# The last image's halves in one woven body, with weight sets and banks of their own for the last unit of experts

**Profile.** How to read it: one execution, slowest core, us unless ns; L and a number is a source line. 1 busy time by engine, 2 the same in 40 slices (tenths; PEclk the granted TensorE clock), 3 DMA queues, 4 the chain that set the end, 5 groups by cost and what they waited for, 6 DMA issues and landing times.

```text
span 4738.7 us, 57761 instructions
## 1 busy us (share of the span) xinstructions
PE 3969.3 (84%) x20178; PEld 2730.7 (58%) x20178; DVE 4160.9 (88%) x5173; ACT 3082.4 (65%) x7523; POOL 940.8 (20%) x580
## 2 busy tenths in 40 slices
PE   5756648989889998988989998989889998768787
PEld 3636434676557754676557755676557755544554
DVE  1099999999999999999999999999999999999421
ACT  4536526777668856777668856777568856455562
POOL 2327000341006300351005400341005300000000
PEclk8878869999999999999999999999999999888898
DMA  4323101232023311232013211232023210000001
GB/s 139 102 56 116 29 0 31 73 95 60 19 58 101 86 33 32 76 93 59 19 51 107 83 36 26 75 96 62 20 56 103 86 28 19 18 21 24 28 28 32
DMA packets 227492, 269.67 MB, mean 57 GB/s; under 512 B 27900, under 2 KB 189956, under 8 KB 227076
## 3 DMA queue, kind: packets, MB, share of 16 engines
q0 software_dynamic: 46080, 151.03, 11.0%
q1 hardware_dynamic: 181124, 114.95, 8.6%
HBM read 242.54 MB, written 23.34 MB: 56 GB/s over the span
## 4 chain that ended last, share of the span: by engine, by line
DVE 48%; PE 34%; issue 7%; ACT 4%; DMA 4%; POOL 3%; SPq 1%; DVEq 0%; POOLq 0%; ACTq 0%
PE bank L597 9%; DVE srt_b L846 4%; DVE srt_b L830 4%; DVE srt_a L791 3%; DVE srt_a L793 3%; PE bank L1610 3%; PE bank L1605 3%; DMA gath<-quads,idx 3%; PE bank L1590 3%; POOL gath L758 3%; DVE srt_a L868 3%; DVE srt_b L793 3%; DVE srt_a L858 3%; DVE srt_a L866 2%; DVE act L1690 2%
## 5 line engine op out<-in xcount | busy, mean ns | idle before, releaser
L758 POOL DMA_INDIRECT gath<-quads,idx x576 | 940.6, 1633 | 2844.3 <-DVE idx L722 1942.4
L597 PE MATMUL bank<-diag,gath 128*128 128x128 f32 x4608 | 610.9, 296 | 149.4 <-DMA gath<-quads,idx 149.3
L639 ACT ACTIVATE diag<-ident,w 128x128 f32<-128x128 f32 x2304 | 703.4, 394 | 27.3 <-DVE w L737 27.2
L597 PEld LDWEIGHTS bank<-diag,gath 128*128 128x128 f32 x4608 | 594.7, 211 | 187.9 <-DMA gath<-quads,idx 165.9
L1590 PEld LDWEIGHTS bank<-e2w,act 128*128 128x128 f32 (+1 forms) x3072 | 426.7, 205 | 172.3 <-issue 169.3
L1610 PE MATMUL bank<-gated_u,e2w 128*128 128x512 f32 (+1 forms) x768 | 434.9, 650 | 91.3 <-DVE act L1690 88.7
L1605 PE MATMUL bank<-mu_t,e2w 128*128 128x512 f32 (+1 forms) x768 | 432.6, 647 | 73.9 <-DMA e2w<-moe_w_t 54.0
L1690 DVE TENSOR_TENSOR act<-act,bank 128x512 f32<-128x512 f32 (+1 forms) x384 | 261.0, 680 | 196.4 <-PE bank L1610 163.1
L1590 PE MATMUL bank<-e2w,act 128*128 128x128 f32 (+1 forms) x3072 | 428.7, 288 | 1.5 <-DVE act L1690 1.5
L830 DVE TENSOR_TENSOR srt_b<-srt_a 128x1024 f32<-128x1024 f32 (+3 forms) x208 | 370.8, 1783 | 2.8
L1658 ACT ACTIVATE act<-bank 128x512 f32<-128x512 f32 (+1 forms) x384 | 228.5, 595 | 207.0 <-PE bank L1605 202.8
(11 more groups left out here) (339 smaller groups left out, 8101.5 us busy)
## 6 DMA issues: line engine op xcount, KB each, us to landing
e2w<-moe_w_t SPq DMA_DIRECT2D x256, 170.5 KB
quads<-xn_tok SPq DMA_DIRECT2D x128, 128.0 KB, 2.5
e1w<-L_ffn_w SPq DMA_DIRECT2D x256, 64.0 KB
e2w<-moe_w_t SPq DMA_DIRECT2D x256, 64.0 KB
gath<-quads,idx POOLq DMA_INDIRECT x576
e2w<-moe_w_t SPq DMA_DIRECT2D x128, 42.5 KB
x_tok<-x SPq DMA_DIRECT2D x8, 512.0 KB, 4.0
out<-tm SPq DMA_DIRECT2D x16, 256.0 KB, 2.5
```

Of the source, the lines that this page charges most:

```text
L597: ins = T.matmul(FB[q % 2][:, k * P:(k + 1) * P], gath[:, g % 2, k, s * C:(s + 1) * C], diag[:, g % 2, 4 * k + s], start=(s == 0), stop=(s ...
L639: ins = SC.activation(diag[:, g % 2, n], ident[:], ACT.Copy, scale=w[:, n:n + 1])
L758: pool.indirect_dma_start(gath[:, g % 2, k], None, quads, bass.IndirectOffsetOnAxis(idx[:, TG * g + k:TG * g + k + 1], 0)).then_inc(sem["g ...
```

**Old kernel.**

- time, median of 3 runs: 4748.96 us (4736.45 to 4749.79)
- the profiled execution's own time: 4740.47 us
- span of the profile: 4738.7 us
- TensorE (PE) busy: 3969.3 us, 84%
- VectorE (DVE) busy: 4160.9 us, 88%
- ScalarE (ACT) busy: 3082.4 us, 65%
- GpSimd (POOL) busy: 940.8 us, 20%
- DMA queues q0 and q1, share of 16 engines: 11.0% and 8.6%

**Task.**

```python
x = x + deformable_conv(gn(x))                 # 9 taps, gathers at learned offsets
x = x + nonlocal(gn(x))                        # corr = x3 @ x3.T / c; sort each row of 1024; take 128 ranks
t = to_tokens(x)
t = t + attn(ln(t))                            # windows of 4, 16 and 32 keys, plus a residual
t = t + moe1(ln(t))                            # 8 experts, 128x128 each, gelu, top 2 by gates
t = t + mamba2(ln(t))                          # 8 heads of 32, conv of 4, a scan over the tokens
t = t + moe2(ln(t))                            # 8 experts, h = silu(x@w1) * (x@w3), 341 wide, y = h@w2
```

**Modification.** The drain body is gone: its work joins the late body, so that C of the last half and M of the last image's halves stand in the same woven strings as the last sort. For the last unit of M alone, each of the eight experts has a place for its weights in the buffers of the sort (`srt_a`, `srt_b`, `corr`) with a semaphore of its own, asked for once the last ranks are written, and four banks in turn in place of two. In all bodies, the weights of an expert of M come packed in one transfer in place of five, those of moe1 in one in place of two, and the latter are asked for by ScalarE in its own strand in place of SyncE. The order strings of all bodies but the fill are new (their contents are left out below).

```diff
-        def sp_C(sp, i, h):
-            for e in range(E8):
...
-                sp.dma_start(e1w[:, e % E1_SLOTS, 0], A["L2_ffn_w1"][e]).then_inc(sem["e1_in%d" % (e % E1_SLOTS)], 16)
-                sp.dma_start(e1w[:, e % E1_SLOTS, 1], A["L2_ffn_w2"][e]).then_inc(sem["e1_in%d" % (e % E1_SLOTS)], 16)
-                yield
+        def fetch_e1(act, e):
+
+            act.dma_start(e1w[:, e % E1_SLOTS].rearrange("p a c -> p (a c)"), A["moe1_w_t"][e]).then_inc(
+                sem["e1_in%d" % (e % E1_SLOTS)], 16)
...
         def act_C(act, i, h):
+            act.wait_ge(sem["y1_ps"], unit("y1_ps", i, h, 0))
+            settle(act)
+            for e in range(E1_SLOTS):
+                fetch_e1(act, e)
+            yield
...
                 ins.then_inc(sem["gy"], 1)
+                if e + E1_SLOTS < E8:
+                    fetch_e1(act, e + E1_SLOTS)
...
+        def last_unit(i, h):
+            return isinstance(i, int) and i == IMGS - 1 and h == 1
+
+        def experts_w(i, h, e):
+
+            if not last_unit(i, h):
+                return e2w[:, e % 2]
+            size = 2 * HID + 3 * C
+            home = (srt_a, srt_b, corr)[e // 3][:].rearrange("p g n -> p (g n)")
+            return home[:, e % 3 * size:(e % 3 + 1) * size]
+
+        def wide_banks(i, h):
+
+            return (FB[0], FB[1], MB[0], MB[1]) if last_unit(i, h) else (MB[0], MB[1])
+
         def sp_M(sp, i, h):
             for e in range(E8):
-                sp.wait_ge(sem["y2_ps"], unit("y2_ps", i, h, max(0, 3 * (e - 1))))
+                if last_unit(i, h):
+                    sp.wait_ge(sem["ranked"], unit("ranked", i, h))
+                else:
+                    sp.wait_ge(sem["y2_ps"], unit("y2_ps", i, h, max(0, 3 * (e - 1))))
                 settle(sp)
-                sp.dma_start(e2w[:, e % 2, 0:HID], A["moe2_w1_t"][e]).then_inc(sem["e2_in%d" % (e % 2)], 16)
-                sp.dma_start(e2w[:, e % 2, W3:W3 + HID], A["moe2_w3_t"][e]).then_inc(sem["e2_in%d" % (e % 2)], 16)
-                for k, m in enumerate(HTILES):
-                    sp.dma_start(e2w[0:m, e % 2, W2 + k * C:W2 + (k + 1) * C],
-                                 A["moe2_w2_t"][e, k * P:k * P + m]).then_inc(sem["e2_in%d" % (e % 2)], 16)
+                arrived = last_in[e] if last_unit(i, h) else sem["e2_in%d" % (e % 2)]
+                sp.dma_start(experts_w(i, h, e), A["moe2_w_t"][e]).then_inc(arrived, 16)
                 yield
...
-                    T.matmul(MB[r % 2][0:m, :], e2w[:, e % 2, k * P:k * P + m], mu_t[:], start=True, stop=True).then_inc(sem["m_ps"], 1)
+                    T.matmul(X[r % len(X)][0:m, :], experts_w(i, h, e)[:, k * P:k * P + m], mu_t[:], start=True, stop=True).then_inc(sem["m_ps"], 1)
...
-            body(IMGS, False, False, True)
...
+            if second and not first:
+                return both(make(eng, i - 1, 1), make(eng, i, 0), make(eng, i, 1))
...
+            return both(make(eng, i - 1, 0), make(eng, i - 1, 1), make(eng, i, 0), make(eng, i, 1))
```

More of the change, by code:

```diff
@@ L58 @@
     SP_early=(
-        "CCCFFFCCCCC"
+        "FFF"
     ),
     ACT_early=(
-        "FFFFFFFFFFFFFFFFFFFFFFFFFFFFFFFFFFFFFFFFFFFFFFFFFFFFFFFFFFFFFFFFFFFFFFFFFFFFFFFFFFFFFFFFFFFFFFFF"
-        "FFFFFFFFFFFFFFFFFFFFFFCFCFFCFFFCCCCCCCFCCCFCCFFCCFCFCFFFFFFFFFCFCFFCCCCCCCCCCCCCCCCCCCCCCCCCCCCC"
-        "CCCCCCCCCCCCCCCCCC"
+        "CFFFFFFFFFFFFFFFFFFFFFFFFFFFFFFFFFFFFFFFFFFFFFFFFFFFFFFFFFFFFFFFFFFFFFFFFFFFFFFFFFFFFFFFFFFFFFFF"
+        "FFFFFFFFFFFFFFFFFFFFFFFFFFFCFCFCFCCCFCFFCCCCFCFCCCFFCFCFCFCFFFFFFFCCCCCCCCCCCCCCCCCCCCCCCCCCCCCC"
+        "CCCCCCCCCCCCCCCCCCC"
     ),
     PE_early=(
-        "FFFFFFFFFFFFFFFFFFFFFFFFFFFFFFFFFFFFFFFFFFFFFFFFFFFFFFCFCCCCFCCCFCCCFFFFCCFFFFFFFFFCFCFFCCCCCCCC"
+        "FFFFFFFFFFFFFFFFFFFFFFFFFFFFFFFFFFFFFFFFFFFFFFFFFFFFFFFCFCCFCCFFFFCCCCCCFFFFCCFFFFFFFFCCCCCCCCCC"
         "CCCCCCCCCCCCCCCCCCCCCCCCCCCCCCCCCCCCCC"
@@ L70 @@
     DVE_early=(
-        "SSSSSSSSSSSSSSSSFFSSSFSSFSSSSSSSSSSSSSSSFSSSFSSFFSSFSSSSSSSSSSSSSSSSSSSSSSSSSSSSSSSSSSSSSSSSSSSS"
-        "SSSSSSSSSSSSSSSSSSSSSSSSSSSSSCSSCSSSSSSSSCCSSCSSCSSSSSSSSSSSSCFFSSCFSSFSSCFCSSCSSSCSSCSSCSSSSSSS"
-        "SSSSSSSSSSCSSCSSSSSSSSSSSCSSCSSCSSCSSCSSSCCSSCSSCSSCSSSSCSSSSCCSSSSCCSSSSCCSSSSCSSCSSC"
+        "SSSSSSSSSSSSSSSSFFSFSSFSSSSSSSSSSSSSSSFSFSFFSFSSSSSSSSSSSSSSSSSSSSSSSSSSSSSSSSSSSSSSSSSSSSSSSSSS"
+        "SSSSSSSSSSSSSSSSSSSSSSSSSSSSCSSCSSSSSSSSSSCCFFSCFSSCSSSSFSSFSSSCSCSSSSCSCSCSCSCSCSSSSSSSSSSSSSSS"
@@ new lines @@
+        "SSSCSSCSSSSSSSSSSCSSCSSCSCSCSCCSSCSSCSCSSSSCSSSSSCSCSSSSCCSSSCCSSSCSSCSSCSSSSSSSSSSSSS"
+    ),
+    PE_full=(
+        "FFFCMCCMFCCFFFCCCCCCMMFMFMMFMCCMMFMFMMMFFMMMCMMCMFCCFCMCCMCCCMFFCCCFCCCMCMCCMMCMCCMFCCMCMMMMFMMM"
+        "FMMCMFCCCCCCCCMMCMMCMMMFMMMFCMMMCMMMCMMMCCFMFMCCFCCFFCMMMCMMFCMMMFMFFMMMFMMMFMFMMMMFMFFMFFCMCCFC"
+        "CFFFCCCFCCCMMFMMFMFCMCMFMMFFCFCMMMCCMCMCCMFCCCMMMCCCFCCCCCCMMCCCMMMCCMCMMMMFFFMCMMCCCCCCCCMMCMMC"
+        "MMMFFMMMMCMMMFCMMMFFCFMMMCCMMMFFCCMMMFCCMMFFMCMMMMCMMMCMFFFMMMMMMMMMMMM"
+    ),
@@ L74 @@
+    ACT_full=(
+        "CFFMCCMFCFMCCCFMCFFCCCCFMCCCCMMCFFMCFMCMCFMMFMMFFMCCMCCCFCFCCCFCFMCCMCCMCMCCMCMMMCFMCCCMCCCCCCCC"
+        "MCMMCCMCFMFCCMMMCCFFFFFFMCCCFFFFFFCCCFFFFFCFMFCMFFFFCCMCCMFFFFMFFFFFMFFFFMFFFFMFFFFFMFFFFFFFFMMM"
+        "FFCFFCFMFFCFFCCCMFFCFFFFCCCFCFFFCFFCFMFFCFFCMMCFFFCFFMFFCFFMMCFFFFFFFFFMMCFFCFFCCMCCMFMCCMCCFCCC"
+        "CMCCMCMCMMCFCCFCFMCCCCCCCCMMCMCCMCFMFMMCCFMMFFCCFMCCCFFMMCCCFMCMFCMFMMCCCMMFFFMMMM"
     ),
     SP_full=(
-        "CCCMMCMCCCCFFCCCMMMMMMMMMCCCCMCMFMMMM"
-    ),
@@ L78 @@
[L78 to L88, removed]
+        "MMMFFMMMMMMMMMMFMMMMM"
@@ L89 @@
     ),
     DVE_full=(
[L91 to L94, removed]
+        "MCSCMSSSSSSMSMSCCMSCMSMSCMSSSSSSSSSCSMSCSMSSSSCMCSCSCMCSCMFFSMSFSSSFSSSSSSSSMSSMSSSMSSSSSCMSSCMS"
@@ new lines @@
+        "SMSSSSSSSSCSSCMSSMSCSCMCSCCFSCFSCMCFMFSFSCSSSSCSMSCSSSSCCSSSCCSSCMSCSMSSCSMSSSSSMSSSMSSMMSSSSSSM"
+        "SSCSCSSSSSMSMSMSMSCCMSMSCSCSSSSSSSSSSSCSSSCMSSSMSSCMCSCSCSCSCSSSSSMSSSMSSSMSSSSSSSSSMSSMSCMSCSSS"
+        "FSFMSSSSSCSCMSSMSCFSCSCFSCCMFSCMSCMCSSSSSCSSMSCSCSSMSCCSSMSCCSMSCSMSCSMCSSSMSMSMSSSSSSSSSS"
+    ),
+    DVE_late=(
+        "MCSCMSSSSSSMSMSCCMSCMSMSCMSSSSSSSSSCSMSCSMSSSSCMCSCSCMCSCMSMSSSSSSMSSSSMSSSMSSSSMSSSSMSCMSCSSSSM"
+        "SSSSSCSSCSSMSCSMCSCSCCMSCSCMCSMSSSCSSSSSCMSCSSMSCSCSMSSCSCSMSCMSCSMSSCSMSMSSSSMSMSMSMSMSMSSSSMSS"
+        "CMSCMSSSSMSSMSSCCMSSCSSCSSSSSSSMSSCSMSCSSMSSSCMCSCSCMCSCMSSSSSSSMSSMSSSMSSSSMSSSSSMSSSMSCSSCSMSM"
+        "SSSSSSSCSSCMSSCSCSCMCCSMCSCMCSSSCSSSSSSCSCSSSSCCSSSCSCSSSCSSCSSCSMSMSSSSMSMSMSMSMSMSCCMMCCMCCMCM"
+        "CMCCCCCCMMMMMMMCMCMCCMCMCCCCMCCCMCMCCMCCCMCMCMCCMMMMMMMMMMMMMMMMMMMMMMMMMMMMMMMM"
@@ L95 @@
     ),
     PE_late=(
[L97 to L100, removed]
+        "FFFCMCCMFCCFFFCCCCCCMMFMFMMFMCCMMFMFMMMMMMCMMCMCCCMCCMMCCCMCMCCMMCMCCMCMCCMMCCCMMMCCMCMMMMMCMCCC"
+        "CCCCCMMCMMCMMMMMMMCMMMCMMMCMMCCMMMMMCCMMMCCMMMMCMMMMCMMMMCMMMMMMMMMMMMCMMMCCMMCCMMMMMCCCMCCCMMMM"
@@ L101 @@
+        "MMMMCCMMMMMMMMMCMCMCCMMMCMCCMMCMCCMCMCCMMCCCMCMCCMCCCMMMCCMMCMMMMCMMCCCCCCCCMMCMMCMMMMMCMMMMCMMM"
+        "CCCCCCCCCCMMMMMCMCCMMCCMMMMMCCCCCCMMMMMMMCCMMMMCMMMCMMCCMCCCMMCCCMCMCCMCCCMMCMCCMCCCMCCMCMMMMMMM"
+        "MCCCCCCCCCMMCMMCMMMMMMCMCMMCMMMMCCMMMCCMMCCMMMMMCMMCMMCMMMMMMMMMMMMMMMMMMMMMMMMMMMMMMMMMMMMMMMMM"
+        "MMMMMMMMMMMMMMMMMMMMMMMMMMMMMMMMMMMMMMMMMMM"
     ),
     ACT_late=(
-        "CMFFFCMFCMCCCFCMFFFFCCCFCCCCMCMMFCMMFMCFMCMMMCMMCMCCCMCCMCMCCCCMCMCCCMCMCMCMCMCCMCMCCCCCCCCMCMCC"
@@ L104 @@
-        "MCMMMCCMMMMCCMCCCMCCCMCMMCCCCMMMMCMCCCCCCCCMCCMMCCCCMMMCMCMCCMMMMCCCCMCCMCCMCMCCCCCMMCCMCMCMCMCC"
-        "MCCCCCCCCCMMCCCMMCMMMCCMMCCMCCCMMCCMCCMCMMCCCMM"
+        "CFFMCCMFCFMCCCFMCFFCCCCFMCCCCMMCFFMCFMCMCFMMFMMMCCMCCCMCCCMCCMCMCCCMMCCMCMCMMCCCMCCCCCCCCCMMCCCM"
+        "CMMCCMMMCCMMCCCMMCCCMCCMMMCCMCCMMMMMMMMMMMCCMMCMMCCCCMCCCMMCCCCCMMCMCMCMCMMMCMCMCCMCCMCMCCCMMCCC"
+        "MCMCCMCMCCMCCCMMCCCCCCCCMCMCCCMMCCMMCCCCCCCCCCCCCCMMMMMCMCMCMMCCCMCMCCCCMCCCCMMCMCMCCMMMCMCCCMCC"
+        "MCCCMCMCCCMCCCMCMCMCMCCCMCCCCCCCCMMCCCMCMMCCMMCCMMCCCMCCCMMCCMMCCCMMMMMMMMMMMMMMMMMMMMMMMMMMMMMM"
@@ L106 @@
+        "MMMMMMMMMMMMMMMM"
     ),
     SP_late=(
[L108 to L128, removed]
@@ L129 @@
-    SP_drain=(
-        "CCCMMMCCCMCCMMMMMMMMMMMMMM"
+        "MMMMMMMMMMMMMMMMMMMMMMMMMMMMMMMMMMMM"
     ),
@@ L323, in build @@
             expd=2, probd=2, prob_ps=2, prob_sb=2, ctx_ps=1, ctx_sb=1, att_out=1, t1=1,
-            e1_in0=96, e1_in1=96, e1_in2=64, logit=1, g_e=1, g_exp=1, gated=1, gt_ps=1, gt_sb=1, h_ps=E8, gelu=E8, gy=E8, y1_acc=E8,
+            e1_in0=48, e1_in1=48, e1_in2=32, logit=1, g_e=1, g_exp=1, gated=1, gt_ps=1, gt_sb=1, h_ps=E8, gelu=E8, gy=E8, y1_acc=E8,
             y1_ps=E8, t2=1,
@@ L329, in build @@
             m_ln_v=1, m_std=1, m_r=1, m_u=1, m_ut=1, m_utsb=1, m_logit=1, m_ge=1, m_gexp=1, m_gated=1,
-            e2_in0=80 * 4, e2_in1=80 * 4, gate_diag=E8, m_ps=7 * E8, m_sb=4 * E8, hh=3 * E8, y2_ps=3 * E8, out_sb=1,
```

(67 more changed lines are left out.)

**Effect.** Run time went down by 0.65%.

The changed kernel takes 4711.28 us (median of 5 runs, 4704.98 to 4715.53), the kernel before 4748.96 us (5 runs, 4736.45 to 4757.7). The two medians are 37.7 us apart. The recorded ratio, which is not the quotient of the two medians (0.9921), is 0.9935, with a 95% interval from 0.9918 to 0.9951: faster by 0.65%, some 31 us. The forecast was 70 us.

The account below looks back on a forecast made before the run. VectorE's sort was taken to bound the body until 4417 us, the tail being bound otherwise by latency chains and weight reloads. The terms summed as 4749 - 35 - 23 - 12 = 4679 us, range 4635 to 4722 us.

Parts of the forecast that it names:

- The term for the last unit: Last half's second experts at the end: resident weights and four banks leave TensorE nearly gapless, 130 to 107 us, 23 us gained.
- TensorE's 104 us of busy time: In the last half's second experts, 4609 to 4739 us, TensorE was taken to work about 104 of 130 us.
- The term for moving a unit under the sort: One unit of second experts leaves the tail: 55 us off the 192 us stretch, 20 back on VectorE, net 35 gained.
- The term for the full bodies: Six full bodies: packed weights, ScalarE asking for first experts' weights, new orders; 12 us allowed, either sign possible.
- The feared loss from expert steps in front of the sort: Six full bodies: waiting steps before VectorE's sort lose 12 us each, 72 us, giving 4763 us; slower by over 0.3%: 0.04.

**Why the direction was right and the size was not.**

The forecast was 4679 us, 70 us off, as a sum of three terms: 35 us from taking one unit of second experts out of the tail and under the last sort, 23 us from the last unit's resident weights and four banks, 12 us from packing, requests and orders in the full bodies. A unit here is the second experts of one half of an image, and the tail is what follows the last sort. In the two traces the same three places give -2.7, +41.3 and -3.1 us, which is the 35.4 us between the ends of the profiled work. Over all runs the ratio is 0.9935, some 31 us.

**The main cause of the measured gain is the last unit of second experts, whose reloads of weights went away.** It took 126.0 us and takes 84.7 us. With this part alone put into the kernel before, the unit took 92.8 us and the ratio to that kernel was 0.9926 (0.9903 to 0.9949), which can't be told from that of the whole change (0.9935, 0.9918 to 0.9951). In the changed kernel with the weights reloaded in the usual two sets the unit took 112.5 us, with two banks as with four, and with the eight sets kept and two banks 86.5 us. So 26 us are the resident weights', about 2 us are the banks', and the 13.5 us between 126.0 and 112.5 are left to the packing and the new orders together. The rest isn't worth nothing by itself: the change without resident weights and extra banks still had the ratio 0.9967 (0.9953 to 0.9981), some 16 us, most of it these 13.5 us. Some 4 us of them are reloads that take 0.65 us less in each of six waits, and with resident weights there is none left to shorten; 4.6 us are the unit ahead, which ends closer to the scan's output. Whether the rest adds something to the last unit's part is left open by the runs: the whole change had 0.9935, and with two banks 0.9910 (0.9893 to 0.9927).

**The term for the last unit named the right mechanism and was too small: 23 us forecast, 41 us measured.** It took TensorE's 104 us of busy time as fixed, and counted the idle time alone as gain. Those 104 us were misread first: their window starts at 4600 us, 10 us ahead of the scan's output, and in the 126 us of the unit TensorE was busy for 95 us, 5 us of them until the unit ahead had ended. And busy time hangs on the clock. Before, TensorE waited for the reload once per expert, and what it did just behind the wait ran at the lower of its two levels, 1.2 GHz: a pair of products took 1.71 us there and 0.86 us a few microseconds later at 2.4 GHz. From the end of the unit ahead on, with 366 products in both traces, the granted clock was 0.83 before and 0.96 after. Idle time fell from 30.2 to 8.5 us and busy time from 90.1 to 75.1 us. So 15 of the 41 us are clock, 22 are idle time, and 4.6 are the unit ahead, which now ends 1.1 us behind the scan's output and not 5.7 us. The Trainium skill, "TensorE: Matmul & The Clock Gate", in Part 1 on the clock gate, has the same: the throttled state is the default, "and activity releases the throttle". This case's trace agrees, with 1.71 and 0.86 us for the same pair.

**The term for moving a unit under the sort failed in two steps, and it is where the forecast broke: 35 us forecast, -2.7 us measured.** The first was that the unit would go there at all because TensorE has time there (55 us idle in 200). Idle time isn't readiness. The experts of the last image's first half need that half's scan, and its output came at 4400.6 us, 28 us ahead of the sort's end (4402.4 us and 16 us before). All that fitted under the sort was their norm and most of their routing. What did move was the unit before them, which ended at 4341 us in place of 4405 us and was off the path in either place; after it TensorE was busy for only 39 of 87 us and its clock was 0.60. The first half's attention, first experts and scan took 234 us under the sort (4166.3 to 4400.6 us), where the last half's took 173 us alone. Whether an order that brings them forward would make the experts ready in time was not tried and stays open.

The second step was the price: that the experts' 81 us of TensorE work lengthened the tail by 55 us, an estimate worked out from no row, so that the last half's own chain would take 137 us alone. With all expert steps put behind it, that chain took 173.1 us, with them woven in 187.1 us. The woven unit costs 14 us there. It fills gaps in which each engine waits for another, and it holds up the clock, 0.95 with it and 0.72 without. So by this run even a unit that was ready under the sort would have given back some 14 us, less the VectorE time it takes from the sort.

**What came back on the other side.** The last half's sort took 262.2 us from the end of the half before to its own end, for 254.9 us before. VectorE did 2 us more work in it, routing and statistics of the next experts, and waited more: the trace of the changed kernel has 5.1 us of VectorE's waits there in three pieces (2.1 us for an experts' product, 1.8 us for the scan's sums, 1.2 us for ScalarE), that of the kernel before has none. With all expert steps of the last image put behind, the sort took 254.0 us again. In the three runs that kept the changed orders and altered the last unit's weight sets, its banks or both it took 257.9 to 258.1 us. So about 4 us are shown as the price of the weave; the other 4 us are of this profile.

**The term for the full bodies was 12 us and is nothing that these traces can show.** From the first sorted half of image 1 to that of image 7 the trace shows 3185.3 us before and 3192.3 us after, and between 3183 and 3189 us in four runs with the same new full bodies. With the old full bodies and only the last unit changed it shows 3195.0 us, so traces of the same orders lie up to 10 us apart. VectorE works 3101.6 of 3185 us there before and 3118.6 of 3192 us after: its idle time is 84 and 74 us, and the work that stands in the stretch grew by more than the idle time shrank. The feared loss from expert steps in front of the sort, 12 us a body, isn't there either.

**The resident weights were not preloaded.** They were to be asked for once the last half is sorted. SyncE's strand holds the store of the first half's output ahead of them, and so they were issued at 4617.4 us and later, 189 us behind the sort's end:

```profile
L1552 SPq DMA_DIRECT2D srt_a<-moe_w_t x3: 379/387/441, 4617.4 to 4618.5; - x3
```

It did no harm. The norm and the routing of the last unit take until 4629 us in the chain, and the first three sets landed within 5.6 us of their issue. What the places of their own give is that all eight requests go out at once and none waits for its slot's last reader. On the reload itself, the Trainium skill's "DMA: Bandwidth & Descriptors", in its anatomy of one DMA on the GpSimd path, fits a time of about 2.0 us plus bytes over 436 GB/s; by it 533 KB are an estimated 3.3 us. The packed reload, issued by SyncE on the hardware queue, took 3.48 us in its chain, so that form of the Trainium skill is close here.

**What to carry to other kernels.**

Idle time of an engine under a full one is room only for work whose inputs are there: look up when the producer's last result lands before counting a move. Price woven work by the length of the chain without it, not by its own busy time: here 81 us of products cost 14 us in the weave and 115 us alone. And where TensorE waits at every step, count the half-clock products behind each wait as removable too. Resident weights gave back 9 us of busy time beside 17 us of idle time (with two banks, 85.4 to 76.4 us busy in 111.3 and 85.3 us). And lay the window of such a count on the stage itself, since a start 10 us early brought in another stage's work.

**What the runs showed of the hardware beyond the forecast.**

TensorE's clock follows what it did just before, and it tells in the price of a wait of 4 us. With reloads per expert the last unit had 90 us of TensorE busy at clock 0.83, without them 75 us at 0.96, for the same 366 products. With resident weights and four banks the clock depends on the orders as well: from the end of the unit ahead the same unit took 87.2 us at 0.90 in the old orders, 87.3 us at 0.90 with all expert steps of the last image behind the last scan, and 83.6 us at 0.96 in the new orders. And a stretch that is a ring of waits ran at 0.72 alone and at 0.95 once other products filled it.
